# Who rounds the point weights: GpSimd instead of ScalarE in the offset stage

**Trace summary.** How to read it: one execution, slowest core, us unless ns; L and a number is a source line. 1 busy time by engine, 2 the same in 40 slices (tenths; PEclk the granted TensorE clock), 3 DMA queues, 4 the chain that set the end, 5 groups by cost and what they waited for, 6 DMA issues and landing times.

```text
span 905.0 us, 10925 instructions
## 1 busy us (share of the span) xinstructions
PE 774.4 (86%) x3737; PEld 497.3 (55%) x3737; DVE 635.7 (70%) x1176; ACT 456.8 (50%) x801; POOL 257.1 (28%) x200
## 2 busy tenths in 40 slices
PE   3999999789989988878999997999979993019998
PEld 2777766567867765653454544444434441007887
DVE  2467667786687956775799987577658997993332
ACT  1443434446533346674555651344349986954432
POOL 3000000156696601224667652100003420000000
PEclk9999999979999999997999999899999997559999
DMA  8900000005024000000000000000003447800111
GB/s 270 336 2 1 1 0 1 1 1 129 5 72 138 13 1 1 1 1 1 1 1 1 2 1 1 0 1 0 1 0 150 175 162 304 309 14 33 50 47 59
DMA packets 30412, 51.72 MB, mean 57 GB/s; under 512 B 3027, under 2 KB 25619, under 8 KB 29206
## 3 DMA queue, kind: packets, MB, share of 16 engines
q1 hardware_dynamic: 28752, 49.50, 16.0%
q10 hardware_dynamic: 1606, 1.52, 0.5%
HBM read 34.23 MB, written 16.78 MB: 56 GB/s over the span
## 4 chain that ended last, share of the span: by engine, by line
PE 65%; ACT 13%; DVE 12%; issue 6%; DMA 2%; POOL 1%; ACTq 1%; DVEq 0%; SPq 0%; POOLq 0%
PE pair L1394 9%; PE pair L1441 9%; PE pair L1059 5%; PE pair L1296 4%; PE pair L1326 4%; PE pair L1311 4%; PE pair L1167 4%; PE pair L1063 3%; DVE wide L1895 3%; PE pair L1104 2%; PE pair L1337 2%; PE pair L1201 2%; ACT upq L991 2%; ACT g2q L997 2%; PE pair L1041 2%
## 5 line engine op out<-in xcount | busy, mean ns | idle before, releaser
L901 ACT ACTIVATE hat<-pair 128x1024 f32<-128x1024 f32 x64 | 65.2, 1023 | 54.6 <-PE pair L1296 54.5
L1746 DVE SCALAR_TENSOR_TENSOR hat<-pair,hat 128x1024 f32<-128x1024 f32 x64 | 77.6, 1218 | 21.3 <-ACT hat L901 14.3
L1419 PE MATMUL pair<-xqs,wuT 128*128 128x512 f32 x192 | 84.6, 601 | 4.8 <-ACT up_stage L947 4.8
L1394 PE MATMUL pair<-xqs,wgT 128*128 128x512 f32 x192 | 85.4, 603 | 0.0
L1441 PE MATMUL pair<-wdT,hid 128*128 128x256 f32 x384 | 83.1, 379 | 0.4 <-DVE hid L1943 0.4
L673 POOL TENSOR_TENSOR hat<-hat 128x1024 f32<-128x1024 f32 x30 | 70.7, 2358 | 36.6 <-DVE hat L1746 36.6
L1441 PEld LDWEIGHTS pair<-wdT,hid 128*128 128x128 f32 x384 | 72.9, 190 | 11.1 <-DVE hid L1943 1.2
L565 POOL TENSOR_TENSOR rstd<-lnt,half 128x8 f32<-128x8 f32 (+2 forms) x15 | 26.6, 1776 | 144.8 <-DVE lnt L1485 144.8
L1419 PEld LDWEIGHTS pair<-xqs,wuT 128*128 128x128 f32 x192 | 36.8, 194 | 51.4 <-issue 51.1
L1059 PE MATMUL pair<-wT,ft_sb 128*128 128x256 f32 x256 | 64.5, 395 | 0.0
L1012 ACT ACTIVATE hid<-wide,unit 128x768 f32<-128x768 f32 x32 | 32.6, 1026 | 57.2 <-DVE hid L1943 43.7
(11 more groups left out here) (225 smaller groups left out, 1742.2 us busy)
## 6 DMA issues: line engine op xcount, KB each, us to landing
up_far<-up_stage SPq DMA_DIRECT2D x24, 512.0 KB, 2.6
ups<-up_far SPq DMA_DIRECT2D x8, 1536.0 KB, 6.8
x_sb<-in_x_dram SPq DMA_DIRECT2D x8, 512.0 KB, 7.5
c_sb<-in_ctx_dram SPq DMA_DIRECT2D x8, 512.0 KB, 7.9
ctx<-in_ctx_dram SPq DMA_DIRECT2D x32, 128.0 KB
out_dram<-x_sb SPq DMA_DIRECT2D x16, 256.0 KB, 2.1
ctx<-in_ctx_dram SPq DMA_DIRECT2D x16, 126.0 KB
four<-in_c_four_dram SPq DMA_DIRECT2D x1, 1280.0 KB, 8.2
```

Of the source, the lines that this page charges most:

```text
L901: nc.scalar.activation(ramp(n), sides_of(n)[:].rearrange("p i t -> p (i t)"), ACT.Relu).then_inc(relu_done, 1)
L1394: last = mm(bank[2 + oc][:], wgT[:, c, oc * 128:(oc + 1) * 128], xqs[:, s, c, :], start=(c == 0), stop=(c == DC - 1))
L1419: last = mm(bank[2 + oc], wuT[:, c, oc * 128:(oc + 1) * 128], xqs[:, t % 2, c, :], start=(c == 0), stop=(c == DC - 1))
L1746: V.scalar_tensor_tensor(ramp(n), sides_of(n)[:].rearrange("p i t -> p (i t)"), 0.0, ramp(n), ALU.max, ALU.add).then_inc(hat_done, 1)
```

**Old kernel.**

| what | value |
|---|---|
| median of 3 runs | 907.72 us (906.54 to 908.33) |
| profiled execution | 906.77 us, span 905.0 us |
| busy share PE, DVE, ACT, POOL | 86%, 70%, 50%, 28% |
| offset stage, 370 to 380 us: PE, DVE, ACT, POOL busy | 8.62, 7.59, 6.87, 2.31 us |
| L851 and L855, rounding on ACT, 128x512 | 621 ns each, 8 of each |
| L601 and L606, residuals on POOL, 128x512 | median 1158 and 1156 ns |
| L692, POOL CAST, 128x1024 int16 to float32 | mean 1198 ns |

**Task.**

```python
off  = (query @ w_off + b_off).reshape(B, L, H, P, 2)          # H = 16 heads, P = 4 points
attw = softmax((query @ w_attw + b_attw).reshape(B, L, H, P))
sx = clip(off[..., 0], 0, 1); sy = clip(ref_y + off[..., 1], 0, 1)
ix = ((sx + 1) * L - 1) / 2;  x0 = floor(ix);  fx = ix - x0    # hy comes from sy in the same way
sampled = v[x0] * (1 - fx) * m0 * hy + v[x0 + 1] * fx * m1 * hy   # m0, m1 mask rows out of range
out = einsum('bhlpd,bhlp->blhd', sampled, attw) @ w_out + b_out
```

**Change tried.** The two ScalarE steps that round `ccx` to bf16 are gone. GpSimd makes each part by a copy that rounds, directly ahead of the subtraction that uses it, and takes over the waits that ScalarE had.

```diff
             def first_residual(g):
 
+                pool.wait_ge(ccx_ready, g + 1)
+                if g >= 2:
+                    pool.wait_ge(parts_turned, g - 1)
+                nc.gpsimd.tensor_copy(part_rows(g, 0), ccx_rows(g)).then_inc(hi_done, 1)
                 pool.wait_ge(hi_done, g + 1)
                 pool.wait_ge(w63_ready, g + 1)
                 nc.gpsimd.tensor_tensor(ccx_rows(g), ccx_rows(g), part_rows(g, 0), ALU.subtract).then_inc(res_done, 1)
 
             def second_residual(g):
 
+                pool.wait_ge(res_done, g + 1)
+                nc.gpsimd.tensor_copy(part_rows(g, 1), ccx_rows(g)).then_inc(mid_done, 1)
                 pool.wait_ge(mid_done, g + 1)
                 nc.gpsimd.tensor_tensor(part_rows(g, 2), ccx_rows(g), part_rows(g, 1), ALU.subtract).then_inc(lo_done, 1)
...
-            def first_part(g):
-
-                act.wait_ge(ccx_ready, g + 1)
-                if g >= 2:
-                    act.wait_ge(parts_turned, g - 1)
-                nc.scalar.activation(part_rows(g, 0), ccx_rows(g), ACT.Copy).then_inc(hi_done, 1)
-
-            def second_part(g):
-                act.wait_ge(res_done, g + 1)
-                nc.scalar.activation(part_rows(g, 1), ccx_rows(g), ACT.Copy).then_inc(mid_done, 1)
-
...
-                for tick, step in ((2, exponent), (10, keep_rows), (7, second_part), (5, first_part)):
+                for tick, step in ((2, exponent), (10, keep_rows)):
```

**After the run.** About level: a run takes 0.46% less time than it did.

The changed kernel takes 902.06 us (median of 6 runs, 900.47 to 903.26), the kernel before 906.39 us in the runs taken beside it (6 runs, 904.54 to 908.33): 4.33 us less, ratio 0.9954, 95% interval 0.9938 to 0.9969. The profiled execution took 902.12 us, its span 900.2 us (before 905.0).

The account below looks back on a forecast made before the run. The prediction took the offset stage's alternating chain of TensorE projections and ScalarE copies as the bound. It summed 4 + 1 - 0.8, about 4.2 us off 907.72, to 903.5 us, within 900.5 to 907.0.

Parts of the forecast that it names:

- ScalarE's queue: Offset stage: one 0.52 us rounding per pair delays copies the next projection waits for; removing 16 gains about 4 us.
- TensorE caps half of it: Offset stage: pairs with a turn of parts gain only about 0.2 us, so a two-pair group gains about 0.7 us.
- The price through VectorE: Offset stage: GpSimd's added work stretches VectorE by up to 1 us a group, costing 0.5 to 1 us in all.
- The end of the stage: Offset stage's end: parts come earlier from GpSimd, VectorE waits less, last group's weights come perhaps 1 us sooner.
- the sooner parts: Rival theory: parts ready without two trips through ScalarE, so turn and copies behind wait less; no chance given.

**Why the prediction was right, and which of its terms were not.**

**The main cause: ScalarE's queue, as forecast.** In the offset stage ScalarE's copies out of PSUM and TensorE's projection of the next pair of sequences wait for each other, and one rounding of 0.62 us stood between the copies of each pair. Without it a group of two pairs takes 9.56 us instead of 10.37, and eleven steady pairs 52.47 instead of 57.04: 4.57 us, about the whole difference of the medians (906.39 to 902.06 us). With GpSimd still making every part, but two copies of the same size, whose result nobody reads, put back in ScalarE's queue for each group, the group took 10.38 us, the eleven pairs 57.06, and the kernel 905.38 us beside 905.97.

**TensorE caps half of it, as forecast.** Each group of two pairs has one turn of parts, TensorE's transpose of the three bf16 parts. The prediction gave the pair without a turn the full 0.52 us and the pair with one only 0.2 us, since TensorE waited little there: 0.7 us a group. The second rounding moved alone gained 0.50 us a group, the first alone 0.30, both 0.81. TensorE's wait in the second case was 0.24 us, not the 0.1 to 0.2 us taken from the average, so this term was a little small: 4 us for 4.57.

**The price through VectorE was not there.** The prediction took off 0.5 to 1 us because GpSimd's added work would stretch VectorE's instructions by up to 1 us a group and so the stage. Both steps failed. VectorE's instructions do stretch: beside GpSimd its subtraction for the softmax took 0.78 us and one normalisation 0.69 us, 0.42 and 0.41 us without. But before the change one of GpSimd's two subtractions already stretched the VectorE instruction that makes `tx` to 1.27 us in each steady group; the new order meets others, and VectorE's busy time fell from 7.94 to 7.60 us a group. Nor does it bind in the steady pairs. With GpSimd's roundings doubled VectorE was busy 8.09 us and the group took 9.55 us: VectorE's wait for the turn of parts fell from 4.3 to 2.9 us over three groups and took the stretch up. With the second rounding moved alone VectorE was busy 9.17 of 9.86 us, and the group was as long as ScalarE and TensorE made it.

The Trainium skill, GPSIMD Engine Reference, section 1 (Specifications), says that GpSimd shares its SBUF interfaces with VectorE and contends with VectorE's instructions that have two SBUF inputs or run in a mode that uses both ports. The trace agrees for the subtraction, which has two SBUF inputs. The normalisation, `tx` (0.28 us alone, 1.27 beside GpSimd) and `ty` (0.34 and 1.25 us) read one tensor each; the trace shows that they stretch, and not in which mode they run.

**The end of the stage: 0.66 us for 1, as the rest of a larger gain and a loss.** The prediction had the last weights come 1 us sooner, because TensorE would wait less than 2.93 us for a part and VectorE less for the turn. The last weights came 1.89 us sooner after the last pair. An earlier wait of TensorE for a part, 2.29 us, was gone, and with it VectorE's wait of 0.88 us behind it. More came from VectorE's own instructions, which GpSimd's subtractions stretched less in the new order (1.27 and 1.25 us before, 0.28 and 0.34 after, one other 0.73 instead of 0.28): the opposite of the price. The second wait stayed (2.88 us, now for GpSimd alone), and 1.23 us was given back behind the last weights.

The give-back is the clock. From 1.3 us behind that wait up to 409.0 us TensorE was granted 0.50 of its clock, 1.2 of 2.4 GHz, and the last turn began 1.87 us after its parts were ready. With the wait filled by ten spare matmuls the clock stayed at 1.00, and the stretch from the last weights to the first sampling matmul took 6.54 us instead of 8.34. That is one profile of each; the medians (902.06 and 901.12 us, each taken beside its own runs of the kernel before) don't separate the two. The kernel before loses clock here too, from 405.3 to 412.1 us, and its stretch took 7.11 us. How much is lost differs between executions: with the same program up to this point, and two fillers for ten behind it, the clock was back at 406.3 us and the stretch took 6.52 us. The prediction didn't ask what the clock would do.

The Trainium skill, TensorE: Matmul & The Clock Gate, Part 1, says that the gate passes half or all of the pulses by how busy TensorE has been, and that one and the same kernel starts with more or fewer slow matmuls in different runs. The trace agrees on the levels, 0.50 and 1.00; here it is in the middle of a kernel that runs differ, with the clock back at 409.0 us in one and at 406.3 us in another.

**The total.** Forecast 4 + 1 - 0.8 = 4.2 us; measured 4.57 + 0.66 = 5.2 us up to the sampling stage in one profile, 4.8 us in the whole span of the same profiles, and 4.3 us in the medians, whose interval goes from 2.8 to 5.6 us. The errors of the terms don't cancel: against the profile the sum is 1 us too small, the 0.8 us price most of it. That 4.2 lies so near the 4.3 us of the medians is luck within their scatter. The absolute forecast, 903.5 us, lies 1.4 us above 902.06 because it counted from 907.72 us, and the kernel before had 906.39 us beside the changed one.

Open is what the sooner parts are worth by themselves. With the spare copies in ScalarE's queue the last weights came 1.97 us sooner than before and the end of the stage was 2.5 us shorter in one profile, part of it by a clock that was low for 3.4 instead of 6.8 us; the timed runs show 0.6 us, with an interval from 2.3 us faster to 0.4 us slower. In the steady pairs they are worth nothing (57.06 us with the spare copies, 57.04 before).

**What to carry to other kernels.**

An engine that is busy half of the time can still sit in the loop that sets a stage: look for its short instructions between two copies that a busier engine waits for, and count the gain pair by pair, each capped by the wait that it meets. To test such a theory put work of the same size, with no use, back into the queue: here that alone took the 4.57 us of the steady pairs back. Charge contention only after asking which instructions already meet each other before the change, and whether the stretched engine has waits that take the stretch up; at the end of a stage, where it has none, the stretch counts. Where the bottleneck stands still for some microseconds near the end of a stage, look at its clock in the stretch behind.

**What was not expected of the hardware.**

GpSimd's rounding of 128x512 took 0.61 us at the shortest, as long as ScalarE's (0.62 us), and 0.69 and 0.73 us in the steady groups, each time beside a VectorE normalisation. In the last group both roundings took 0.61 us, and the chain from weights to parts is 3.88 us long, as before (3.89 us). With 1.04 us (median) for its cast of 1024 elements, which has other types, an estimate is (1040 - 609) / 512 = 0.84 ns an element.

The Trainium skill, GPSIMD Engine Reference, section 3.1 (Elementwise), has 1.03 cycles an element for loop bodies of one or two operations, and section 1 (Specifications) a clock of 1.2 GHz, an estimate of 0.86 ns an element. The trace agrees, with 0.84 ns.

A pause of TensorE of 2.88 us was followed by half the clock for 6.8 us in one execution, and one of 2.87 us, after the same program, for 3.3 us in another. Pauses of 0.68 and 1.72 us, with busy stretches between them, in the kernel with the wait filled, were followed by none.
